# Retiming the last table of a fused two-layer attention kernel: one norm's transposes, the feed-forward fills and the empty slots

### What is the reference?

```python
def block_forward(x, context, ...):                    # 20 heads of 64
    x = cross_attention(layer_norm(x, g1, be1), layer_norm(x, g1, be1), wq1, wk1, wv1, wo1, bo1) + x
    x = cross_attention(layer_norm(x, g2, be2), context, wq2, wk2, wv2, wo2, bo2) + x
    return geglu_ff(layer_norm(x, g3, be3), w_ff1, b_ff1, w_ff2, b_ff2) + x
...
def _L1_xattn_ref(hidden_states, encoder_hidden_states, ...):   # 8 heads of 20
    residual = hidden_states
    enc, ca = encoder_hidden_states[:, :end_pos, :], encoder_hidden_states[:, end_pos:, :]   # 252 and 4 rows
    hs = _mha(hidden_states @ Wq, enc @ Wk, enc @ Wv)
    ca_q1 = jnp.einsum('btc,th->bch', ca, Wq_ca)
    ca_hs1 = _mha(ca_q1[:, indices, :], residual, residual)
    ca_hs2 = _mha(ca_hs1 @ Wq, ca @ Wk_ca, ca @ Wv_ca)
    return (hs + ca_hs2[...]) @ Wout + b_out + residual
```

### Which lines change?

In the last table: in the third `enc` slot of batch 5 the fills `y2` of batch 6 and `q2_0` of batch 7 change places and banks, and ten identity products ahead of them go. In the `enc` slots of batch 6, `ln2T` of batch 7 moves into the slot in which its rows are computed, and `ff0` to `ff4` each move up a slot, and with them what follows; two of the five empty slots go. Identity products become fewer between there and the `ca` slots of batch 7. `c2T`, `c2w` of batch 6 and `blocks` of batch 7 move one slot back relative to the attention. On VectorE, a norm's scaling (`affine`) comes behind the rows when both are in one slot. Nothing is computed differently.

```diff
-    ("enc", -2, ["k2_1+0 v2_1+0 rows1+0", "ln1T+0 v2_2+0 res1+0", "q2_0+0 y2-1 low1+0 ~0,0,10,0", "cq1T-1 x3T-1"]),
+    ("enc", -2, ["k2_1+0 v2_1+0 rows1+0", "ln1T+0 v2_2+0 res1+0", "y2-1 q2_0+0 low1+0", "cq1T-1 x3T-1"]),
     ("cross", 0, [...]),
     ("ca", -1, ["- -", "- - sum2+0 var2+0"]),
-    ("enc", -1, ["cq1T+0 - rows2+0", "ln2T+0 - res2+0 ~10,0,0,0", "ff0+0 ff1+0", "ff2+0 cq2-1 ~0,5,0,0"]),
-    ("none", 0, ["ff3+0 ff4+0 ~0,0,6,0", "s2-1 keyT+0 s2exp-1 ~0,5,0,0", "- - s2norm-1", "p2T-1 y2+0 ~0,0,11,0", "c2T-1 x3T+0"]),
-    ("ca", 0, ["q2T+0 c2w-1 ~4,0,0,0", "v2p+0 blocks+0"]),
-    ("enc", 0, ["final-1 -", "- cq2+0 ~0,0,4,0", "s2+0 - s2exp+0 s2norm+0 outres+0", "- p2T+0 ~6,0,0,0"]),
+    ("enc", -1, ["cq1T+0 ln2T+0 rows2+0 ~0,0,10,0", "ff0+0 ff1+0 res2+0", "ff2+0 cq2-1", "ff3+0 ff4+0 ~0,5,0,0"]),
+    ("none", 0, ["s2-1 keyT+0 s2exp-1", "- y2+0 s2norm-1 ~0,5,0,0", "p2T-1 x3T+0 ~0,0,3,0"]),
+    ("ca", 0, ["q2T+0 c2T-1 ~4,0,0,0", "v2p+0 c2w-1"]),
+    ("enc", 0, ["final-1 blocks+0", "- cq2+0 ~0,0,4,0", "s2+0 - s2exp+0 s2norm+0 outres+0", "- p2T+0 ~6,0,0,0"]),
...
+LNS = ("ln0T", "ln1T", "ln2T")
...
                 for _, name, b in slot.fills:
-                    take_early(name, b)
+                    if name not in LNS or slot.due(f"rows{name[2]}") is None:
+                        take_early(name, b)

                 due = [(k, slot.due(f"rows{k}")) for k in range(3) if slot.due(f"rows{k}") is not None]
                 for n, u in enumerate(slot.units):
                     for k, b in due:
                         ln_rows(k, b, n)
                     inverse(u)
+                for _, name, b in slot.fills:
+                    if name in LNS and slot.due(f"rows{name[2]}") is not None:
+                        affine(int(name[2]), b)
```

### What does the profiler show before the change?

How to read it: one execution, slowest core, us unless ns; L and a number is a source line. 1 busy time by engine, 2 the same in 40 slices (tenths; PEclk the granted TensorE clock), 3 DMA queues, 4 the chain that set the end, 5 groups by cost and what they waited for, 6 DMA issues and landing times.

```text
span 1115.8 us, 26098 instructions
## 1 busy us (share of the span) xinstructions
PE 1074.8 (96%) x9392; PEld 882.7 (79%) x9392; DVE 708.6 (64%) x1798; ACT 810.1 (73%) x2561; POOL 507.0 (45%) x553
## 2 busy tenths in 40 slices
PE   5999999999999899999999999999999999999998
PEld 4777888888688788788888888788877888787786
DVE  7767766666666466756667566765667666655543
ACT  6777867876776586877778677786778767767656
POOL 2344544444544354544545445543545435444533
PEclk9999999999999999999999999999999999999999
DMA  9201000000000000000000000000000000000000
GB/s 262 85 1 43 1 2 5 2 2 6 5 1 7 8 1 5 1 7 7 1 5 2 7 8 1 5 1 13 2 4 3 7 1 1 1 2 1 7 1 13
DMA packets 13557, 15.15 MB, mean 14 GB/s; under 512 B 3252, under 2 KB 11192, under 8 KB 13432
## 3 DMA queue, kind: packets, MB, share of 16 engines
q1 hardware_dynamic: 12776, 11.19, 3.7%
q10 hardware_dynamic: 656, 2.31, 0.7%
HBM read 12.18 MB, written 1.31 MB: 12 GB/s over the span
## 4 chain that ended last, share of the span: by engine, by line
PE 77%; ACT 11%; DVE 7%; issue 5%; DMA 0%; SPq 0%; ACTq 0%; DVEq 0%
PE o_bank L1117 14%; PE s_bank L1062 13%; PE t_bank L1078 12%; PE pa L1014 10%; PE y_bank L1135 6%; ACT prob L560 6%; PE pb L1014 6%; PE pa L1022 3%; ACT pT L575 3%; DVE nmax L737 3%; PE pb L1203 2%; PE pb L1022 2%; ACT qk_hi L587 1%; PE y_bank L1283 1%; PE pa L1215 1%
## 5 line engine op out<-in xcount | busy, mean ns | idle before, releaser
L474 POOL TENSOR_TENSOR prob<-prob,rinv 128x512 f32<-128x512 f32 (+2 forms) x416 | 424.9, 1042 | 578.8 <-DVE rinv L745 578.8
L560 ACT ACTIVATE prob<-s_bank,nmax 128x256 f32<-128x256 f32 (+2 forms) x832 | 382.9, 472 | 230.6 <-DVE nmax L737 229.9
L737 DVE TENSOR_REDUCE nmax<-s_bank 128x2 f32<-128x512 f32 (+2 forms) x416 | 267.2, 684 | 167.0 <-PE s_bank L1062 166.0
L575 ACT ACTIVATE pT<-t_bank 128x512 f32<-128x512 f32 (+1 forms) x416 | 224.2, 601 | 29.1 <-PE t_bank L1078 28.1
L1078 PE MATMUL t_bank<-ident,prob 128*128 128x128 f32 (+2 forms) x1664 | 214.3, 271 | 0.0
L1078 PEld LDWEIGHTS t_bank<-ident,prob 128*128 128x128 f32 (+2 forms) x1664 | 184.8, 141 | 6.7 <-issue 3.6
L1117 PE MATMUL o_bank<-pT,val_buf 128*64 128x256 f32 x1280 | 173.4, 392 | 7.9 <-ACT pT L575 7.6
L560 ACT ACTIVATION_READ_ACCUMULATOR prob<-s_bank,nmax 128x1 f32 (+1 forms) x832 | 168.7, 203 | 0.0
L806 DVE TENSOR_TENSOR qk_lo<-pa,qk_hi 128x512 fp32r<-128x512 f32 x149 | 102.8, 690 | 47.2 <-ACT qk_hi L587 47.2
L745 DVE RECIPROCAL rinv<-rsum 128x2 f32<-128x2 f32 (+1 forms) x416 | 64.8, 161 | 105.1 <-ACT prob L560 103.1
L1117 PEld LDWEIGHTS o_bank<-pT,val_buf 128*64 128x64 f32 x1280 | 77.6, 136 | 59.3 <-ACT pT L575 16.1
(11 more groups left out here) (233 smaller groups left out, 1855.9 us busy)
## 6 DMA issues: line engine op xcount, KB each, us to landing
wo<-in_w_o SPq DMA_DIRECT2D x2, 800.0 KB, 13.1
xs<-in_x SPq DMA_DIRECT2D x8, 160.0 KB, 2.3
second_buf<-in_w_main ACTq DMA_DIRECT2D x2, 640.0 KB, 4.3
out<-o_sb SPq DMA_DIRECT2D x8, 160.0 KB, 1.9
second_buf<-in_w_ctx SPq DMA_DIRECT2D x1, 960.0 KB, 12.3
second_buf<-in_w_rem ACTq DMA_DIRECT2D x2, 480.0 KB, 5.3
ctx_in<-in_ctx SPq DMA_DIRECT2D x8, 96.0 KB, 2.0
wf<-in_w_f SPq DMA_DIRECT2D x1, 400.0 KB
```

The lines of the kernel that those rows point to most:

```text
L474: pool.tensor_tensor(p, p, r, ALU.mult).then_inc(sems["norm_ready"], 1)
L560: last = act.activation(prob[0:min(q, P), i % RING, t * k:t * k + k], s_bank[i % 2][0:min(q, P), t * TOK:t * TOK + k], ACT.Exp, bias=nmax[ ...
L575: act.activation(pT[:, i % RINGT, :, 0:width], src, ACT.Copy).then_inc(sems["pT_ready"], 1)
L737: dve.tensor_reduce(nmax[0:q, i % RINGT, :], s_bank[i % 2][0:q, :].rearrange("p (t k) -> p t k", t=2)[:, :, 0:k], AX.X, ALU.max, negate=Tr ...
```

### What were the times without the change?

| what | value |
|---|---|
| median of 3 runs | 1123.81 us (1119.8 to 1124.71) |
| profiled execution, its own time | 1117.81 us |
| profiled execution, span | 1115.8 us |
| PE busy | 1074.8 us (96%) |
| ACT busy | 810.1 us (73%) |
| DVE busy | 708.6 us (64%) |
| POOL busy | 507.0 us (45%) |
| chain that ended last | PE 77%, ACT 11%, DVE 7%, issue 5% |

### Faster or slower?

The edit hardly moved the run time (-0.41%).

The changed kernel takes 1115.26 us (median of 20 runs, 1110.38 to 1120.13), the kernel before 1119.68 us in the same number of runs (1114.65 to 1125.99). The ratio is 0.9959 with a 95% interval of 0.9941 to 0.9977: faster by 0.41%, between 0.23% and 0.59%. The span of the profiled execution fell from 1115.8 us to 1110.5 us.

A forecast was written before the change was run, and what follows sets the result against it. TensorE was taken to bound most of the span, batch 7's chain the last table. Terms of -2.3, -4.0 and +0.7 us sum to -5.6, taken as -5.3 us: 1118.5 us, range 1114.5 to 1123.5 us.

The forecast's parts named there:

- The swap of y2 and q2_0: Third enc slot of batch 5: y2 first covers the wait for the low halves; TensorE gains about 2.3 us, which should last.
- Batch 7's norm and feed-forward: Up to the scores of batch 7's ca: earlier feed-forward, fewer identity products and waits, c2T moved out; minus 4.0 us.
- the waits that go: Up to batch 7's ca: about 1.1 us of TensorE's waits were to disappear.
- what is given back: Same stretch: 1.1 us lost again, as low halves hold up the next slot's maxima and y2 may wait for gates.
- blocks (two small products of batch 7's second layer) in a fuller slot: An enc slot where TensorE was only 0.23 us ahead: its work with blocks overruns the exponentials, plus 0.7 us.
- The way to the other side: Delayed batch 6 enc slots and gates set the pace, removed products become idle, clock falls; near 1126 us; slower 0.06.

### Why was the prediction right, and where one term was off?

The prediction was 1118.5 us from a median before of 1123.81 us, a change of -5.3 us or -0.47%, most likely within 0.5%. Measured were -0.41% by the medians of 20 runs, and -4.3 us by the slots of the two traces. That the measured 1115.26 us lie 3.2 us under the forecast is mostly the base and not the change: 1123.81 us was the median of three runs, and that of 20 is 1119.68 us. That the absolute time lies inside the range owes something to the range's width. The forecast change was too large by about 1 us. It summed three stretches and took 0.3 us off for losses.

**The swap of y2 and q2_0: forecast -2.3 us, measured -2.25 us.** The forecast was that the real work of y2 would cover the wait for the low halves (the remainders of the norm's values, which VectorE makes and q2_0 needs), which ten identity products had filled. So it was: the slot went from 8.06 to 5.81 us. With the swap alone in the kernel before, it took 5.79 us, and the 13 slots behind it took 63.28 us against 63.29 us, so nothing was given back on the path.

**Batch 7's norm and feed-forward: forecast -4.0 us, measured -2.79 us. This is the term that was mis-sized.** The mechanism was right as far as the traces show it: the norm is transposed in the slot of its rows, so that the feed-forward starts 3.9 us behind the last rows instead of 6.6 us. Up to there the forecast was close, 2.8 us earlier against a measured 2.70 us; no run made this move alone. It was not the number of identity products: with 14 of them taken out of the kernel before and nothing else, TensorE waited 1.4 and 1.8 us more in their place, and from ff2 to ff3 and from ff3 to p2T, the two stretches that had held them, it took 4.36 and 9.03 us as against 4.37 and 9.04 us. The forecast put another 1.2 us behind the start of the feed-forward, and there it failed: 0.92 us were won up to y2, but 0.81 us lost again between y2 and x3T. In the terms of its sum, TensorE's work was to fall by 4.0 us, 3.4 us of products and 0.6 us of c2T, and its busy time fell by 3.19 us; and the waits that go (1.1 us) were to equal what is given back (1.1 us), but idle time rose by 0.40 us, to 2.50 us. One of the new waits was not foreseen and was shown: VectorE had the normalising of batch 6's token scores (the small second attention, over 4 keys) queued behind the sum that waits for y2, so that p2T and x3T waited for them. With the token scores put ahead in the changed kernel, the wait of 0.64 us went and the scores of batch 7's ca came 0.69 us earlier, which is most of the 0.81 us. The other new waits, 0.9 and 0.6 us for ScalarE's copies of the transposed probabilities and 0.4 us for a bank, were read from the trace and not tried. The Trainium skill, Perfetto Trace Analysis, section "Tensor Engine Instruction (MATMUL, LD_WEIGHTS)", says that ScalarE, VectorE and GpSimd take their instructions strictly first in, first out. The trace agrees: in the changed kernel the normalising started on VectorE only at 1073.82 us, behind the sum that had waited 1.79 us for y2.

**blocks (two small products of batch 7's second layer) in a fuller slot: forecast +0.7 us, measured +0.74 us.** The slot went from 3.84 to 4.58 us, because TensorE had been only 0.23 us ahead of the exponentials in it. With blocks moved on into the next slot of the changed kernel, in place of four identity products, the slot was 3.84 us again and the two slots together 0.61 us shorter.

**The way to the other side** was a slower kernel, near 1126 us, through idle time in place of the removed products and a clock that falls in the gaps. Neither outweighed the gain: in the changed kernel TensorE's waits for the exponentials fell from 0.7 to 0.2 us in this stretch, and its idle time rose by 0.40 us only. But the fear was sound: with the 14 products taken out of the kernel before and nothing else, the kernel took 1120.5 us and was slower by 0.22% (0.06% to 0.38%), with no gain on the path and, in its profile, the clock at its lower level behind a wait of 1.8 us.

**The main cause of the measured -0.41%** (4.42 us between the medians) is therefore the sum of two pieces of real work brought forward in TensorE's order, -2.25 us for y2 and -2.79 us for batch 7's norm and feed-forward with the slots that became superfluous, less 0.74 us for blocks: -4.30 us. At an equal granted clock the spans come near it, with 3.8 to 4.1 us: 1108.5 to 1109.1 us after against 1112.5 to 1112.9 us before at a clock of 1.000, and 1111.5 to 1111.7 us against 1115.4 to 1115.8 us at 0.997. The profiled spans differ by 5.3 us: to the 4.30 us comes a fall of the clock in the profile of before, 1.41 us, in a slot that the change does not touch, and the changed kernel had come to the last table 0.36 us later.

### What carries over to other kernels?

An identity product that fills a wait is not time to be won: it is won only when real work moves into its place or the thing it waits for comes earlier, and taken out alone it can cost the clock (here +0.22%, with no execution of ten above a clock of 0.995 against 12 of 19). When a chain is shortened, list what is queued on each in-order engine behind an instruction that waits for that chain; such work, early enough in the old order, becomes the next wait. Compare small changes slot by slot or at an equal granted clock, since here one fall of the clock costs a third of the whole effect.

### What did the runs show of the hardware that was not expected?

The spread of the times, up to 1% within one kernel, is nearly all the granted clock: the changed kernel had spans of 1108.5 us at a mean clock of 1.000, 1111.5 us at 0.997 and 1113.4 us at 0.995, three, two and four times to the tenth. The clock fell in the middle of a kernel that was 96% busy: after TensorE had worked for 3.19 of 4 us it was at half rate for some 3 us in one execution of the kernel before, and in the profile of the changed kernel it kept its full rate behind 3.18 of 4 us, with the same waits in the same place (0.82 us for the exponentials and 0.62 us for ScalarE's copy, against 0.81 and 0.62 us). So these two traces give no condition under which it falls. The half rate is the level of 1.2 GHz. The Trainium skill, TensorE: Matmul & The Clock Gate, section "What's actually happening", describes the clock as gated at two levels, of which activity releases the upper. The windows at 0.50 and 1.00 agree with the two levels.
